# A mixture-of-experts transformer block on one core: GpSimd reads both flags at the head of the experts, SyncE waits for the last landings

## Chip, core and metric

One core of a Trainium2 chip. The metric is the device time of one execution in microseconds; the kernel before has a median of 848.58 us over 3 runs (847.63 to 851.54 us).

## What is computed

One block of a small language-model tower over 4 x 1024 tokens of width 256: embeddings from four bases, attention with 16 heads in which queries, keys and values are the same projection, then eight experts of which each token takes two. Cut to what matters here:

```python
h = tok(x)                                   # softmax(coeff[x]) @ bases * 16 + bias
h = h + attn(layernorm(h), Wv, bv, Wo, bo)   # q = k = v
h = h + ffn(layernorm(h), router, w13, w2)

def ffn(x, router, w13, w2):
    topk_logits, topk_idx = top_k(x @ router, 2)
    weights = softmax(topk_logits)
    x_sort = x[token_ids_sort]               # the 8192 pairs of token and expert, by expert
    gate, up = split(ragged_dot(x_sort, w13, group_sizes))
    out_pairs = ragged_dot(silu(gate) * up, w2, group_sizes)
    return zeros.at[token_ids_sort].add(out_pairs * w_sort[:, None])
```

## The kernel before

The program has five hand-written instruction streams, one for each engine, that meet by semaphores only. `tower` builds them from two stages: `attention` (embedding, attention, router, and a table that puts the 8192 pairs of token and expert into tiles of 128 rows by expert) and `experts`.

In `experts` each tile is gathered by GpSimd with an indirect DMA (`gather`, L1537), turned by a transposing DMA of SyncE (`turn_x`, L1516), multiplied by TensorE with its expert's first matrix (`up`, L1587), passed through ScalarE and VectorE (L1637, L1668 to L1675), turned again (`turn_hidden`, L1521), multiplied with the second matrix (`down`, L1596), copied by ScalarE (L1642), and added to the output by GpSimd with an indirect DMA that accumulates (`scatter`, L1553). GpSimd gathers four tiles ahead, `XBUF`. Scatters count their landings in two semaphores, `y_out0` for even and `y_out1` for odd tiles, 16 for each scatter.

Two flags of one number each are worked out on the way. `more` says that the pairs need the full number of tiles (`ETILES`, 72) or that scatters next to each other could meet in a row; otherwise `USUAL`, 68 tiles, will do and scatters needn't wait for the one right before them. `flag` says that attention has to be done over in a safer way: then all engines meet and go through a second pass of attention and experts. Each engine's program holds code for all cases, and branches over what it doesn't need. `If(c)` is a compare and branch to the end of its body where c doesn't hold.

GpSimd's part of the experts is `gpsimd` (L1535 to L1574). It first gathers four tiles, waits for both flags to be set (`flags_ready`, L1569), loads `more` into a register (L1570) and has two branches one after the other: L1571 for 72 tiles, L1573 for 68. Each is written out in full, and ends with two waits for all landings (L1567). In a branch each gather waits for the weighing and the first product of the tile four before it (L1559, L1560).

The last thing of each engine's program is `again` (L1769): run the first pass, load `flag` (L1771), branch over the second pass (L1772). Behind that the block ends with a DRAIN on each engine and a barrier (both have the line L1782 in the profile): four engines count up a semaphore, GpSimd waits for the four and then releases them. Only GpSimd waits for the landings of the scatters, so only its arrival says that the output has been written.

```python
        def again(eng, run, *programs):
            run(eng)
            needed = eng.value_load(g.flag[0:1, 0:1], min_val=0, max_val=1)
            with eng.If(needed > 0):
                for n, program in enumerate(programs):
                    meet(eng, n + 1)
                    if program is not None:
                        program(eng)
```

Of the kernel before, what the change touches and what calls it, by code (L numbers as in the profile page):

```python
# [58 lines left out]
ETILES = 2 * T // P + E  # L59
ECOLS = ETILES + 2  # L60
USUAL = ETILES - 4
# [1415 lines left out]
def experts(g, out, sem, tmp):  # L1477
# [8 lines left out]
    y_out = [sem("y_out0"), sem("y_out1")]  # L1486
# [45 lines left out]
            turn_x(k, 0)  # L1532
        steps(sp, body)

    def gpsimd(pool):  # L1535
        def gather(j):
            pool.indirect_dma_start(xs_w[:, j % XBUF, :], None, g.xrows,  # L1537
                                    bass.IndirectOffsetOnAxis(g.idx_tok[:, j:j + 1].bitcast(U32), 0),
                                    bounds_check=T - 1, oob_is_err=False).then_inc(xs_in[j % XBUF], 16)

        pool.sem_inc(y_free, XBUF + 1)
        pool.wait_ge(zeroed, 1)
        for j in range(XBUF):
            gather(j)

        def scatter(m, apart):
            if m >= 2:
                pool.wait_ge(y_out[m % 2], 16 * (m // 2))
                pool.sem_inc(y_free, 1)
            if m >= 1 and apart == 1:  # L1550
                pool.wait_ge(y_out[(m - 1) % 2], 16 * ((m - 1) // 2 + 1))
            pool.wait_ge(y_copied, m + 1 + FREE)
            pool.indirect_dma_start(out, bass.IndirectOffsetOnAxis(g.idx_tok[:, m:m + 1].bitcast(U32), 0),  # L1553
                                    y_s[:, m % XBUF, :], None, bounds_check=T + 2 * P - 1, oob_is_err=True,
                                    compute_op=ALU.add).then_inc(y_out[m % 2], 16)

        def run(tiles, apart):
            for j in range(XBUF, tiles):
                pool.wait_ge(weighed, j - XBUF + 1)  # L1559
                pool.wait_ge(up_mm, j - XBUF + 1)  # L1560
                gather(j)
                if j >= XBUF + 3:
                    scatter(j - XBUF - 3, apart)
            for m in range(tiles - XBUF - 3, tiles):
                scatter(m, apart)
            for k in range(2):
                pool.wait_ge(y_out[k], 16 * (tiles // 2))  # L1567

        pool.wait_ge(flags_ready, 2)  # L1569
        more = pool.value_load(g.more[0:1, 0:1], min_val=0, max_val=1)  # L1570
        with pool.If(more > 0):  # L1571
            run(ETILES, 1)
        with pool.If(more < 1):  # L1573
            run(USUAL, 2)  # L1574

    def tensor(pe):
# [83 lines left out]
    def vector(dve):  # L1660
# [27 lines left out]
        steps(dve, body)  # L1688

    return sync, gpsimd, vector, scalar, tensor  # L1690


def tower(nc, ins, out):
    with ExitStack() as whole:
# [3 lines left out]
        made = {}  # L1698
# [6 lines left out]
        g = Parts()  # L1705
# [46 lines left out]
        def both(first, second):  # L1752
            def program(eng):
                first(eng)
                second(eng)
            return program

        sp_a, pool_a, dve_a, act_a, pe_a = attention(g, ins, out, sem, Carve(room[:]), Carve(early), Carve(late), True)
        sp_e, pool_e, dve_e, act_e, pe_e = experts(g, out, sem, Carve(room[:]))
        used = [made[name] for name in made if name != "met" and name not in by_software and not name.startswith("gathered")]  # L1760
        sp_r, dve_r, pe_r = row_maxima(g, sem, Carve(room[:]))
        sp_b, pool_b, dve_b, act_b, pe_b = attention(g, ins, out, sem_again, Carve(room[:]), Carve(early), Carve(late), False)
        sp_f, pool_f, dve_f, act_f, pe_f = experts(g, out, sem_again, Carve(room[:]))

        def meet(eng, n):
            eng.drain().then_inc(met, 1)
            eng.wait_ge(met, 5 * n)

        def again(eng, run, *programs):  # L1769
            run(eng)  # L1770
            needed = eng.value_load(g.flag[0:1, 0:1], min_val=0, max_val=1)  # L1771
            with eng.If(needed > 0):  # L1772
                for n, program in enumerate(programs):
                    meet(eng, n + 1)
                    if program is not None:
                        program(eng)

        def clear(pool):
            for s in used:
# [2 lines left out]
        with nc.Block() as block:  # L1782
            @block.sync
            def _(sp):
                again(sp, both(sp_a, sp_e), None, sp_r, both(sp_b, sp_f))

            @block.gpsimd
            def _(pool):
                again(pool, both(pool_a, pool_e), clear, None, both(pool_b, pool_f))

            @block.vector
            def _(dve):
                again(dve, both(dve_a, dve_e), None, dve_r, both(dve_b, dve_f))

            @block.scalar
            def _(act):
                again(act, both(act_a, act_e), None, None, both(act_b, act_f))

            @block.tensor
            def _(pe):  # L1800
                again(pe, both(pe_a, pe_e), None, pe_r, both(pe_b, pe_f))
# [32 lines left out]
```

## Time and profile before

| | |
|---|---|
| median of 3 runs | 848.58 us (847.63 to 851.54) |
| profiled execution | 847.0 us |
| its span, first to last instruction | 845.2 us |
| busy share of the span: TensorE matmul | 90% |
| busy share: VectorE, ScalarE, GpSimd | 60%, 65%, 43% |
| mean granted TensorE clock | 0.975 |

The busy times count an engine's own instructions. What its sequencer does alone (loads of a register, branches, waits, the DRAIN at a block's end) is not in them; the trace lists it, with an engine's name and a q (POOLq is GpSimd's sequencer), in the views of single lines. POOL is GpSimd, SP SyncE, ACT ScalarE, DVE VectorE, PE TensorE and PEld its weight loads, whose sequencer is PEldq.

### The profile page before, as it was taken

The numbers are of one execution on the slowest core, as the hardware profiler recorded it, in microseconds if no ns is written. First come the engines' busy times: TensorE is split into PE (matmuls) and PEld (weight loads), VectorE is DVE, ScalarE is ACT, GpSimd is POOL, SyncE is SP. The second block draws the span as 40 slices with busy tenths as digits, with TensorE's granted clock in tenths as the row PEclk, the third lists the DMA queues.
The fourth block names the chain that finished last, engine by engine and source line by source line (L and its number), as shares of the span: only waits on it lengthen the run. The fifth ranks groups of instructions, "written<-read, shape, count | busy, mean of one in ns | idle before, by whom it ended". The sixth has DMA issues, their size and how long they took to land.

```text
span 845.2 us, 16619 instructions
## 1 busy us (share of the span) xinstructions
PE 758.7 (90%) x5229; PEld 299.8 (35%) x5280; DVE 505.3 (60%) x1540; ACT 546.0 (65%) x519; POOL 363.6 (43%) x340
## 2 busy tenths in 40 slices
PE   5899999799899999999999997399999999999992
PEld 3222222122232222222222222245555555555551
DVE  8553567456767667775565578855555555555550
ACT  1689999699899999999999995312222222222220
POOL 6771103130652134153203324336666766666742
PEclk9999999899999999999999998699999999999997
DMA  1130101002101110210111026479999998998983
GB/s 41 27 73 1 39 13 38 26 26 76 51 2 51 51 30 23 76 51 14 39 51 43 8 77 85 131 135 161 164 161 160 164 164 158 162 166 144 166 114 44
DMA packets 141353, 67.72 MB, mean 80 GB/s; under 512 B 114817, under 2 KB 136979, under 8 KB 141284
## 3 DMA queue, kind: packets, MB, share of 16 engines
q1 hardware_dynamic: 125252, 49.32, 27.6%
q0 software_dynamic: 16032, 17.55, 13.7%
q8 instruction: 35, 0.57, 0.4%
q14 instruction: 34, 0.28, 0.2%
HBM read 22.52 MB, written 17.56 MB: 47 GB/s over the span
## 4 chain that ended last, share of the span: by engine, by line
PE 65%; DVE 12%; ACT 8%; issue 7%; DMA 5%; another core or an unknown queue 1%; POOL 1%; SPq 0%; POOLq 0%; ACTq 0%; DVEq 0%
PE PS L1587 19%; PE PS L375 18%; PE PS L1596 10%; PE PS L363 9%; ACT shared L835 8%; PE PS L419 2%; DMA slots<-pair_no,room 2%; PE PS L396 2%; PE PS L420 2%; DMA room<-room 1%; DMA room<-xrows,idx_tok 1%; PE PS L468 1%; DVE room L865 1%; DVE room L863 1%
## 5 line engine op out<-in xcount | busy, mean ns | idle before, releaser
L835 ACT ACTIVATE shared<-PS 128x1536 f32<-128x1536 f32 x342 | 464.3, 1548 | 28.8 <-PE PS L363 21.2
L375 PE MATMUL PS<-shared,va 128*32 128x512 f32 x2048 | 274.4, 608 | 3.1 <-DVE room L1355 2.5
L1587 PE MATMUL PS<-w_p,room 128*128 x783 | 182.4, 379 | 2.2 <-DMA room<-room 0.4
L674 POOL DMA_INDIRECT slots<-pair_no,room x60 | 59.6, 993 | 264.4 <-DVE room L1024 250.3
L363 PE MATMUL PS<-room,ak 32*128 32x512 bf16 x1024 | 134.1, 387 | 23.1 <-ACT shared L835 18.0
L1637 ACT ACTIVATE shared<-PS 128x512 f32<-128x512 f32 x68 | 40.6, 597 | 155.7 <-PE PS L1587 155.7
L1553 POOL DMA_INDIRECT out<-room,idx_tok x68 | 110.7, 1628 | 66.0 <-ACT room L1642 40.1
L1668 DVE SCALAR_TENSOR_TENSOR shared<-shared,room,PS 128x512 f32<-128x512 f32 x68 | 50.8, 748 | 123.3 <-ACT shared L1637 123.3
L363 PEld LDWEIGHTS PS<-room,ak 32*128 32x128 bf16 x1024 | 33.1, 91 | 216.8 <-ACT shared L835 173.5
L1587 PEld LDWEIGHTS PS<-w_p,room 128*128 128x128 f16 x816 | 79.9, 98 | 83.5 <-issue 1.2
L1596 PE MATMUL PS<-shared,room 128*128 x816 | 101.3, 273 | 6.7 <-issue 5.3
L1537 POOL DMA_INDIRECT room<-xrows,idx_tok x68 | 72.0, 1058 | 49.1 <-issue 35.5
L1596 PEld LDWEIGHTS PS<-shared,room 128*128 128x128 bf16 x816 | 75.6, 97 | 40.0 <-issue 27.3
L1642 ACT COPY room<-PS 128x256 f32<-128x256 f32 x68 | 25.3, 372 | 60.2 <-PE PS L1596 60.2
L375 PEld LDWEIGHTS PS<-shared,va 128*32 128x32 f32 x2048 | 40.4, 108 | 63.0 <-issue 53.4
L907 DVE COPY room<-PS 128x264 f32<-128x264 f32 x32 | 13.8, 432 | 60.0 <-PE PS L420 59.7
L1675 DVE TENSOR_TENSOR room<-shared,room 128x512 bf16<-128x512 f32 x67 | 46.4, 693 | 2.3
L1673 DVE CAST room<-shared 128x512 bf16<-128x512 f32 x67 | 35.1, 524 | 2.3
L863 DVE CAST room<-PS 128x512 bf16<-128x512 f32 x32 | 22.1, 692 | 23.9 <-remote 17.9
L695 POOL DMA_INDIRECT cw<-coeff,xi x32 | 31.3, 978 | 10.7 <-issue 9.3
L668 POOL TENSOR_TENSOR w_p<-room,w_p 128x1024 bf16<-128x1024 f32 x16 | 34.6, 2164 | 1.4
L874 DVE SCALAR_TENSOR_TENSOR room<-room,part_c 128x512 bf16<-128x512 bf16 x32 | 26.5, 827 | 1.1
(306 smaller groups left out, 622.6 us busy)
## 6 DMA issues: line engine op xcount, KB each, us to landing
room<-w SPq DMA_DIRECT2D x24, 512.0 KB, 4.4
xrows<-room SPq DMA_DIRECT2D x16, 258.0 KB, 3.2
out<-room SPq DMA_DIRECT2D x16, 256.0 KB, 3.4
room<-room SPq DMA_TRANSPOSE x135, 4.2
room<-xrows,idx_tok POOLq DMA_INDIRECT x68, 3.7
out<-room,idx_tok POOLq DMA_INDIRECT x68
slots<-pair_no,room POOLq DMA_INDIRECT x60, 6.3
xT<-xT SPq DMA_DIRECT2D x3, 256.0 KB, 3.7
```

The costliest lines, as they stand in the source:

```text
L363: last = pe.matmul(PS[:, WIDE * (u % BUFS) + i, :], g.ak[r, k0:k0 + P], qf[r, grp % 2, 512 * c:512 * c + 512], start=True, stop=True)
L375: last = pe.matmul(PS[32 * slot:32 * slot + 32, ACC, :], g.va[:, KT * (grp // HG) + kt, c, :], prob[:, (4 * quad + slot) % (RING * WIDE), ...
L674: pool.indirect_dma_start(g.slots, bass.IndirectOffsetOnAxis(pos_i[:, grp % 2, 2 * k + kk:2 * k + kk + 1].bitcast(U32), 0), g.pair_no[:, t ...
L835: act.activation(prob[:, at:at + n, :].rearrange("p n q -> p (n q)"), PS[:, buf:buf + n, :].rearrange("p c q -> p (c q)"), ACT.Exp).then_i ...
L1537: pool.indirect_dma_start(xs_w[:, j % XBUF, :], None, g.xrows, bass.IndirectOffsetOnAxis(g.idx_tok[:, j:j + 1].bitcast(U32), 0), bounds_ch ...
L1553: pool.indirect_dma_start(out, bass.IndirectOffsetOnAxis(g.idx_tok[:, m:m + 1].bitcast(U32), 0), y_s[:, m % XBUF, :], None, bounds_check=T ...
L1587: last = pe.matmul(PS[:, up_bank(k) + half, :], xsT[:, k, 2 * a + c, :], g.w13_p[:, w, c, ds(e, 1), FF * half:FF * half + FF].rearrange("p ...
L1596: last = pe.matmul(PS[:, YB[k % 2], 0:D], hidT[:, k, 4 * a + c, :], g.w2_p[:, w, c, ds(e, 1), :].rearrange("p e d -> p (e d)"), start=n == ...
L1637: act.activation(act_s[:], PS[:, up_bank(k), :], ACT.Silu).then_inc(silu_done, 1)
L1668: dve.scalar_tensor_tensor(hid[:], act_s[:], weight[:, k % 2:k % 2 + 1], PS[:, up_bank(k) + 1, :], ALU.mult, ALU.mult).then_inc(hid_ready, 1)
L1673: dve.tensor_copy(halves[:, k, 0], hid[:]).then_inc(split_step, 1)
L1675: dve.tensor_tensor(halves[:, k, 1], hid[:], halves[:, k, 0], ALU.subtract).then_inc(hid_split, 1)
```

## The change

GpSimd loads `flag` right behind `more`, and adds the two. Where the sum isn't zero it does what it did before, with the landing waits, and the second pass where `flag` asks for it. Where it is zero, it jumps to a branch of its own, which stands last in its program: the 68 tiles, without the waits for all landings at the end. SyncE waits for the landings instead, at the end of its program, behind its branch over the second pass. The other engines' programs are the same; code for 68 tiles now stands three times in GpSimd's.

```diff
-    def gpsimd(pool):
+    def gpsimd(pool, second_pass=None):
...
             for m in range(tiles - XBUF - 3, tiles):
                 scatter(m, apart)
+
+        def landed(tiles):
             for k in range(2):
                 pool.wait_ge(y_out[k], 16 * (tiles // 2))
 
+        def either():
+            with pool.If(more > 0):
+                run(ETILES, 1)
+                landed(ETILES)
+            with pool.If(more < 1):
+                run(USUAL, 2)
+                landed(USUAL)
+
         pool.wait_ge(flags_ready, 2)
         more = pool.value_load(g.more[0:1, 0:1], min_val=0, max_val=1)
-        with pool.If(more > 0):
-            run(ETILES, 1)
-        with pool.If(more < 1):
+        if second_pass is None:
+            either()
+            return
+        needed = pool.value_load(g.flag[0:1, 0:1], min_val=0, max_val=1)
+        unusual = more + needed
+        with pool.If(unusual > 0):
+            either()
+            with pool.If(needed > 0):
+                second_pass(pool)
+        with pool.If(unusual < 1):
             run(USUAL, 2)
...
+        def passes(eng, *programs):
+            for n, program in enumerate(programs):
+                meet(eng, n + 1)
+                if program is not None:
+                    program(eng)
+
         def again(eng, run, *programs):
             run(eng)
             needed = eng.value_load(g.flag[0:1, 0:1], min_val=0, max_val=1)
             with eng.If(needed > 0):
-                for n, program in enumerate(programs):
-                    meet(eng, n + 1)
-                    if program is not None:
-                        program(eng)
+                passes(eng, *programs)
...
             def _(sp):
                 again(sp, both(sp_a, sp_e), None, sp_r, both(sp_b, sp_f))
+                for k in range(2):
+                    sp.wait_ge(made[f"y_out{k}"], 16 * (USUAL // 2))
...
             def _(pool):
-                again(pool, both(pool_a, pool_e), clear, None, both(pool_b, pool_f))
+                pool_a(pool)
+                pool_e(pool, lambda eng: passes(eng, clear, None, both(pool_b, pool_f)))
```

Two places of GpSimd's program show what moves. In the lists a row is an instruction with its line and the semaphores it waits for; plain waits, register moves and the DRAINs are not listed. The first place is the head of the experts, before:

```order
L1537 DMA room<-xrows,idx_tok 128x258 [waits h_stored1,x_stored1,x_stored0,idx_ready,h_stored0,zeroed]
L1537 DMA room<-xrows,idx_tok 128x258 x3
L1570 TENSOR_LOAD more [waits flags_ready]
L1570 ISA x2
L1571 COMPARE_AND_BRANCH
L1537 DMA room<-xrows,idx_tok 128x258 [waits up_mm,weighed] x4
L1553 DMA out<-room,idx_tok 4352x256 [waits y_copied]
```

and in the changed kernel:

```order
L1537 DMA room<-xrows,idx_tok 128x258 [waits h_stored1,x_stored1,x_stored0,idx_ready,h_stored0,zeroed]
L1537 DMA room<-xrows,idx_tok 128x258 x3
L1580 TENSOR_LOAD more [waits flags_ready]
L1580 ISA x2
L1584 TENSOR_LOAD flag
L1584 ISA x2
L1586 REGISTER_ALU
L1586 COMPARE_AND_BRANCH
L1572 COMPARE_AND_BRANCH
L1537 DMA room<-xrows,idx_tok 128x258 [waits up_mm,weighed] x4
```

The load of `flag`, its checks and an addition have come between the load of `more` and the first branch, which now leads to the last branch of the program (L1590).

The second place is the end of GpSimd's program for 68 tiles, before; L1771 and L1772 are `again`, and L1780 is the first of the second pass:

```order
L1553 DMA out<-room,idx_tok 4352x256 [waits y_out0,y_copied]
L1553 DMA out<-room,idx_tok 4352x256 [waits y_out1,y_copied]
L1573 UNCONDITIONAL_BRANCH [waits y_out1,y_out0]
L1771 TENSOR_LOAD flag
L1771 ISA x2
L1772 COMPARE_AND_BRANCH
L1780 ISA [waits met]
```

and in the changed kernel, where these are the last rows of GpSimd's list:

```order
L1553 DMA out<-room,idx_tok 4352x256 [waits y_out1,y_copied]
L1553 DMA out<-room,idx_tok 4352x256 [waits y_out0,y_copied]
L1553 DMA out<-room,idx_tok 4352x256 [waits y_out1,y_copied]
L1553 DMA out<-room,idx_tok 4352x256 [waits y_out0,y_copied]
L1553 DMA out<-room,idx_tok 4352x256 [waits y_out1,y_copied]
L1590 UNCONDITIONAL_BRANCH
```

The waits, the load and the branch behind the last scatter are gone. The waits have come to the end of SyncE's list, here as the difference:

```order
 L1521 DMA_TRANSPOSE room<-room 128x8x128 [waits hid_split] x3
 L1507 UNCONDITIONAL_BRANCH
+L1802 UNCONDITIONAL_BRANCH [waits y_out1,y_out0]
```

SyncE's last row is new: a branch to the end of the block that waits for both semaphores.

## Rows read from the trace of the kernel before

**Rows 1.** The page's first line.

```profile
span 845.2 us, 16619 instructions
```

**Rows 2.** Windows: stretch, length, busy us (x instructions) by engine, clock, DMA share, GB/s.

```profile
core 0: us, PE busy (x) PEld busy (x) DVE busy (x) ACT busy (x) POOL busy (x), PEclk, DMA share, GB/s
...
834.10:845.20 11.10, 0.00 (x0) 0.00 (x0) 0.00 (x0) 0.00 (x0) 0.00 (x0) 0.50 0.14 18
```

**Rows 3.** Timeline, end: start us, length us, engine, line, instruction [idle before <-releaser].

```profile
828.62 1.50 PE L1596 MATMUL PS<-shared,room 128*128 x12 [0.29 <-issue]
...
832.51 1.55 POOL L1553 DMA_INDIRECT out<-room,idx_tok  x1 [1.16 <-DMA out<-room,idx_tok]
```

**Rows 4.** Line 1567: engine, operation, duration ns min/median/max, first and last start us.

```profile
L1567 POOLq EVENT_SEMAPHORE  x1: 17/17/17, 837.4 to 837.4; - x1
```

**Rows 5.** Line 1573.

```profile
L1573 POOLq COMPARE_BRANCH  x2: 41/42/44, 551.4 to 837.5; - x2
```

**Rows 6.** Line 1771, GpSimd's sequencer.

```profile
L1771 POOLq TENSOR_LOAD <-flag x1: 322/322/322, 837.6 to 837.6; - x1
L1771 POOLq FUSED_REGOPS  x1: 178/178/178, 838.0 to 838.0; - x1
```

**Rows 7.** Line 1772.

```profile
L1772 SPq COMPARE_BRANCH  x1: 50/50/50, 823.8 to 823.8; - x1
L1772 DVEq COMPARE_BRANCH  x1: 63/63/63, 826.5 to 826.5; - x1
L1772 ACTq COMPARE_BRANCH  x1: 50/50/50, 830.9 to 830.9; - x1
L1772 PEldq COMPARE_BRANCH  x1: 4414/4414/4414, 834.6 to 834.6; - x1
L1772 POOLq COMPARE_BRANCH  x1: 55/55/55, 838.3 to 838.3; - x1
```

**Rows 8.** Line 1782, the end of the block.

```profile
L1782 POOLq EVENT_SEMAPHORE  x2: 17/17/17, 845.0 to 845.0; - x2
L1782 SPq DRAIN  x1: 62/62/62, 827.3 to 827.3; - x1
L1782 DVEq DRAIN  x1: 69/69/69, 830.1 to 830.1; - x1
L1782 ACTq DRAIN  x1: 80/80/80, 833.9 to 833.9; - x1
L1782 PEldq DRAIN  x1: 66/66/66, 839.1 to 839.1; - x1
L1782 POOLq DRAIN  x1: 3895/3895/3895, 841.0 to 841.0; - x1
...
L1782 PEldq EVENT_SEMAPHORE  x1: 51/51/51, 845.1 to 845.1; - x1
```

**Rows 9.** Line 1507, TensorE's sequencer.

```profile
L1507 PEldq COMPARE_BRANCH  x1: 4354/4354/4354, 829.5 to 829.5; - x1
```

**Rows 10.** Line 1827, the program's start.

```profile
L1827 POOLq DRAIN  x1: 169/169/169, 0.4 to 0.4; - x1
```

**Rows 11.** Line 1570.

```profile
L1570 POOLq TENSOR_LOAD <-more x1: 507/507/507, 547.8 to 547.8; - x1
```

**Rows 12.** Line 1571.

```profile
L1571 POOLq COMPARE_BRANCH  x1: 57/57/57, 548.6 to 548.6; - x1
```

**Rows 13.** Line 1560, from 547 to 560 us.

```profile
L1560 POOLq EVENT_SEMAPHORE  x3: 17/17/17, 553.9 to 559.0; - x3
```

**Rows 14.** Timeline, head of the experts.

```profile
554.71 0.99 POOL L1537 DMA_INDIRECT room<-xrows,idx_tok  x1 [6.63 <-PE PS L1587]
...
558.20 1.19 SPq L1516 DMA_TRANSPOSE room<-room  x1
...
562.38 1.53 PE L1596 MATMUL PS<-shared,room 128*128 x12 [0.79 <-DMA room<-room]
```

## Prediction

> **What bounds the kernel now.** The page gives a span of 845.2 us [rows 1]; the execution itself took 847.0 us, so 1.8 us lie around the span, and the median of the three timed runs, 848.58 us, stands 1.6 us above it. Everything that this change touches lies in two places: the last 11 us, and a few microseconds where GpSimd enters the experts' loop. I read the end first. The table of windows says that from 834.1 us to the end no engine is busy at all [rows 2]: the product matrices, the activations and the scatters are over, and 11.1 us pass on sequencer work, which the engines' busy times don't count. What to see in the timeline is the last row of all, the 68th scatter: it starts at 832.51 us and takes 1.55 us, so it leaves GpSimd at 834.06 us [rows 3].
>
> After that only the views of single lines help, as they list the sequencers' instructions with their start. Followed on GpSimd's queue: the wait for the last landing ends at 837.4 us [rows 4], the second wait sits on the branch of line 1573 at 837.5 us [rows 5], the flag's load starts at 837.6 us and takes 0.32 us, its register work 0.18 us from 838.0 us [rows 6], the branch over the second pass issues at 838.3 us [rows 7], and the next instruction, the DRAIN at the end of the block, starts only at 841.0 us and takes 3.895 us [rows 8], to 844.9 us. Then the barrier: GpSimd gathers the five arrivals at 845.0 us and TensorE's release row ends at 845.15 us [rows 8]. So GpSimd's own chain, 834.1 to 844.9 us, sets the end. After the scatter it consists of 3.3 us of flight of the last scatter, 0.9 us of waits, load and compare, 2.7 us between the branch and the DRAIN, and 3.9 us of DRAIN.
>
> The other four engines arrive earlier: SyncE's DRAIN stands at 827.3 us, VectorE's at 830.1 us, ScalarE's at 833.9 us and TensorE's at 839.1 us [rows 8]. TensorE is the one to watch. Its last matmuls, 1.50 us from 828.62 us on, are over at 830.1 us [rows 3], but its two branches, line 1507 at 829.5 us and line 1772 at 834.6 us, are recorded with 4.354 and 4.414 us [rows 7, 9].
>
> **The change part by part.** *The landing waits leave GpSimd.* Lines 1567 and 1573 cost it 3.3 us from the end of the scatter to 837.4 us. They go to SyncE, which stood at its end-of-block DRAIN from 827.3 us on, waiting for the barrier with nothing queued behind it. Both semaphores are complete at 837.4 us as before, since the scatters before it are not moved. SyncE then has one wait, one branch to the next instruction and a DRAIN of 0.062 us. The branch of line 1573 with the same form took 0.041 us, and its successor started 0.1 us later [rows 5, 6]; from below that is the price, from above it is SyncE's own jump over the second pass, 823.8 to 827.3 us, 3.5 us [rows 7, 8]. I take the lower one, as the target is the next instruction and SyncE has stood there for 10 us: SyncE arrives at 837.7 us (upper end 841.0 us).
>
> *The flag's load and the branch over the second pass leave GpSimd's end.* 0.7 us (837.6 to 838.3 us) and 2.7 us (838.3 to 841.0 us) go. What is left behind the last scatter is the end of the new usual branch, which stands last in GpSimd's program with the DRAIN directly behind it. For a step to the next instruction the price is again 0.1 us or less [rows 5]; the upper end is a fetch as the one removed, 2.7 us, or TensorE's 4.4 us [rows 7]. I take nothing.
>
> Here a rule can be held against the rows. The rows show that a compare and branch is recorded with 0.05 us, but that 2.7 to 3.5 us pass to the next instruction where it jumps over the second pass [rows 7, 8]. The Trainium skill (Advanced Engine Details and Errata, Control Flow Timing) gives about 108 ns for a compare and branch. By that figure, an estimate, the jump is worth 0.1 us, the other 2.6 us would stay at the end of GpSimd's chain as something else, and the gain would be 4.3 us instead of 5.7 us. The rows decide for 2.7 us here.
>
> *The DRAIN of 3.9 us stays*, and is moved forward. It does no work that a row names, and by its start 3.6 us after the last landing it had nothing in flight to wait for. The only other DRAIN of GpSimd, at the program's start, took 0.169 us [rows 10]; that is the lower bound. The upper one: it can't do its 3.9 us before the scatter has landed, and so ends at 837.4 + 3.9 = 841.3 us. I take 3.9 us from the end of the scatter, 834.1 + 3.9 = 838.0 us, as the one row at this place cost that with nothing in flight.
>
> *The head.* GpSimd reads both flags before it chooses. Now it loads `more` at 547.8 us [rows 11], branches at 548.6 us [rows 12] and, after a jump over the long branch, is at line 1573 at 551.4 us [rows 5]; the first wait for TensorE's first tile ends at 553.9 us [rows 13]. So it waits there for 2.4 us. New are the second load with its register work and one addition, 0.7 us by the tail's own rows (837.6 to 838.3 us) [rows 6, 7], and the jump now leads over more code: both branches and the second pass. The jump in the table took 2.8 us (548.6 to 551.4 us) and the one over the second pass 2.7 us, so I see no dependence on length; TensorE's 4.4 us is the dearest. GpSimd arrives at 552.2 us (upper end 553.8 us): before 553.9 us either way. Cost nothing; the cover is the wait for tile 0. Without it, a late fifth gather would delay the transpose that SyncE starts at 558.20 us, and TensorE already waits 0.79 us for that one [rows 14]: from there on it would count in full. The branch code itself, its waits and order of gathers and scatters between head and tail, is the same as before.
>
> *Sum.* Arrivals at the last barrier: SyncE 837.7, GpSimd 838.0, TensorE 839.1 + 0.07 = 839.2 us. TensorE becomes the last one, by its two branches, which the change leaves alone. The end moves from 844.9 to 839.2 us, with the same 0.25 us of barrier behind it: **5.7 us** off, 847.0 to 841.3 us for the profiled execution and 848.58 to **842.9 us** for the median. That is 0.67%; about 0.5%, 4.2 us, is what a measurement of this kernel can tell from no change.
>
> **The rivals.**
> - *The DRAIN waits for the landing.* GpSimd's DRAIN then can't finish before 841.3 us, it stays the last arrival and the gain is 844.9 - 841.3 = 3.6 us: 845.0 us. For it: 3.9 us is far above the 0.17 us at the start, so the scatters have left it something to do. Against it: it took 3.9 us although all had landed. The Trainium skill (DMA: Bandwidth & Descriptors, SWDGE vs HWDGE vs iDMA) says that GpSimd appends descriptors to a ring which the DMA engines drain afterwards; no run here shows whether DRAIN waits for that ring. Chance 0.16.
> - *A fetch is left at GpSimd's end.* The step to the DRAIN costs 2.7 us after all: 834.1 + 2.7 + 3.9 = 840.7 us, a gain of 4.2 us, 844.4 us. For it: each engine's step to the DRAIN over the second pass cost 2.7 us or more. Against it: the target is now the next instruction. Chance 0.10.
> - *SyncE takes GpSimd's place.* Its branch behind the wait costs 3.5 us: 841.0 us, a gain of 3.9 us, 844.7 us. Against it, its code has been standing ready for 10 us. Chance 0.04.
> - *The change does nothing that lasts:* one of the flags is set, so that GpSimd takes the old branch. Against it: 68 scatters are the short table, and the branch at 838.3 us jumped. Chance 0.02, 848.6 us.
> - *Slower:* the new long jump at the head. Place: between line 1586 and line 1590, before the fifth gather. Up to 2.8 + 1.7 = 4.5 us it is hidden; beyond that each microsecond delays TensorE. From 10.2 us on it eats the gain; four times the dearest row, 17.6 us, would give 848.6 - 5.7 + 13.1 = 856.0 us. Nothing in the rows takes that long. Chance 0.04.
>
> **How the numbers follow.** The forecast has the remaining 0.64, and its time is 842.9 us. Its own spread is that of the runs: from the profiled execution's 847.0 us the same sum gives 841.3 us. The range reaches from 841.0 us to 846.0 us, which takes in the rivals of 844.4, 844.7 and 845.0 us with a microsecond of scatter, and leaves out the last two and the tails. Faster by over 0.5%: 0.85 of the forecast (its 0.67% is close to the bound), half of the fetch, a third of SyncE's case and a quarter of the DRAIN's, together 0.64; slower 0.04; the rest, 0.32, within 0.5%.
>
> **What would show it.** In the profile of the changed kernel: GpSimd's flag load next to that of `more` near 548 us, its first wait for TensorE's tile still ending at 553.9 us; no TENSOR_LOAD on GpSimd after the last scatter; its DRAIN starting near 834 us with 3.9 us; a wait on SyncE ending 3.3 us after the last scatter and a DRAIN of SyncE right behind it; TensorE's DRAIN the last of the five, 0.25 us before the end. I am wrong if GpSimd's DRAIN ends after TensorE's, whether by length (first rival) or by a late start (second), or if SyncE's DRAIN does.

## The result, and the profile after

The changed kernel takes 839.92 us in the median of 7 runs (838.44 to 844.11 us), the kernel before 847.63 us in 7 runs of its own (844.66 to 851.54 us). The ratio is 0.9917, with a 95% interval of 0.989 to 0.9944: 7.0 us faster, between 4.7 and 9.3 us. The profiled execution took 839.87 us. It is faster by more than the 0.5% that can be told from no change, as forecast, but the median lies 1.1 us under the range's low end of 841.0 us.

The end first. The timeline of the changed kernel ends with the 68th scatter, which answers to [rows 3]:

```profile
831.66 1.55 POOL L1553 DMA_INDIRECT out<-room,idx_tok  x1 [1.03 <-DMA out<-room,idx_tok]
```

It starts at 831.66 us; the span ends at 838.05 us. So 6.4 us lie behind its start, where it was 12.6 us before (832.51 to 845.15 us). The view of line 1802, the end of the block in the new numbering, answers to [rows 8]; the columns are engine, operation, duration in ns (min/median/max), first and last start:

```profile
L1802 POOLq EVENT_SEMAPHORE  x2: 17/17/17, 837.9 to 837.9; - x2
L1802 DVEq DRAIN  x1: 70/70/70, 828.6 to 828.6; - x1
L1802 POOLq DRAIN  x1: 5635/5635/5635, 831.4 to 831.4; - x1
L1802 ACTq DRAIN  x1: 81/81/81, 832.7 to 832.7; - x1
L1802 SPq COMPARE_BRANCH  x1: 38/38/38, 835.9 to 835.9; - x1
L1802 SPq DRAIN  x1: 13/13/13, 836.0 to 836.0; - x1
L1802 PEldq DRAIN  x1: 66/66/66, 837.8 to 837.8; - x1
...
L1802 PEldq EVENT_SEMAPHORE  x1: 51/51/51, 838.0 to 838.0; - x1
```

The reader is to see who arrives last. SyncE's DRAIN is at 836.0 us. GpSimd's is recorded from 831.4 us for 5.635 us, so it ends at 837.07 us. TensorE's ends at 837.83 us, and 0.2 us later all is over. TensorE is now the one that sets the end, by its two branches. Here they are, with SyncE's wait for the last landing, in the views of lines 1507, 1795 and 1807, which answer to [rows 9], [rows 7] and [rows 4]:

```profile
L1507 PEldq COMPARE_BRANCH  x1: 3802/3802/3802, 828.6 to 828.6; - x1
```

```profile
L1795 SPq COMPARE_BRANCH  x1: 50/50/50, 822.5 to 822.5; - x1
...
L1795 PEldq COMPARE_BRANCH  x1: 4602/4602/4602, 833.1 to 833.1; - x1
```

```profile
L1807 SPq EVENT_SEMAPHORE  x1: 17/17/17, 835.8 to 835.8; - x1
```

At the head, the views of lines 1584, 1586, 1590 and 1560 answer to [rows 6], [rows 12], [rows 5] and [rows 13]:

```profile
L1584 POOLq TENSOR_LOAD <-flag x1: 301/301/301, 546.5 to 546.5; - x1
```

```profile
L1586 POOLq COMPARE_BRANCH  x1: 57/57/57, 547.2 to 547.2; - x1
```

```profile
L1590 POOLq COMPARE_BRANCH  x1: 44/44/44, 550.1 to 550.1; - x1
```

```profile
L1560 POOLq EVENT_SEMAPHORE  x4: 17/17/17, 551.5 to 559.3; - x4
```

The new load is at 546.5 us, the long jump leaves at 547.2 us and has arrived at 550.1 us, and the wait for TensorE's first tile ends at 551.5 us. 1.5 us of waiting are left of 2.4 us (550.07 to 551.54 us): the head is still covered.

Of the 7.1 us between the ends of the two spans (845.15 and 838.05 us), the tail has 6.25 us. The other 0.85 us is in when the last scatter starts. `more` was loaded at 547.8 us before and at 545.7 us now, 2.1 us earlier, with the same program up to there; from there to the last scatter it took 284.7 us before and 286.0 us now.

### The profile page after: what moved, and what is told of

Same layout as the page of the kernel before. It is cut to its first block, busy times and chain, and to the rows that moved or that the text cites. A ratio compares the mean times of both kernels' runs of the same rounds, so it can differ in the third digit from the quotient of the medians.

```text
span 838.0 us, 16619 instructions
## 1 busy us (share of the span) xinstructions
PE 757.0 (90%) x5229; PEld 299.1 (36%) x5280; DVE 505.8 (60%) x1540; ACT 546.1 (65%) x519; POOL 364.3 (43%) x340
## 4 chain that ended last, share of the span: by engine, by line
PE 67%; DVE 10%; ACT 8%; issue 7%; DMA 5%; POOL 1%; another core or an unknown queue 1%; POOLq 0%; SPq 0%; ACTq 0%; DVEq 0%
PE PS L1604 20%; PE PS L375 19%; PE PS L1613 11%; PE PS L363 9%; ACT shared L835 8%; PE PS L419 2%; DMA slots<-pair_no,room 2%; PE PS L396 2%; PE PS L420 2%; PE PS L468 1%; DVE room L865 1%; DMA room<-room 1%; DVE room L863 1%; POOL cw L695 1%
```

## Experiments

In what follows S is the start of the last scatter of the same profile, and a tail is the time from S to the end of the span. The edits are against the changed kernel; that of the landing waits alone is against the kernel before.

**Spread.** The kernel before against itself, with no edit.

> The kernel before, unchanged, timed against itself. The sum of the prediction gave 5.7 us, the measured ratio gives 7.0 us (4.7 to 9.3 us), and the profiled spans differ by 7.2 us, of which the tail behind the last scatter's start has 6.2 us. Theory: what is beyond the tail is the spread of executions, so that this ratio lies within 0.997 to 1.003 with single times several us apart. Rival: the times of one kernel agree to a microsecond and the change has a second gain ahead of the tail; then single times here lie within 1 us.

Measured: ratio 0.9996 (0.9967 to 1.0024); its 12 times lie between 844.4 and 852.34 us, and the 35 times of the kernel before that it was set against between 844.28 and 854.04 us, with a median of 847.08 us. So one kernel's times lie up to 10 us apart, and a median of three, as the 848.58 us that the prediction started from, can lie 1.5 us from that of 35.

The granted TensorE clock goes with this spread. Of the 91 runs of the kernel before that were timed beside the experiments, the 43 with a mean clock of 0.975 or more have a median of 846.07 us, and the 28 with 0.971 or less one of 850.87 us. The profiles show one place of it. In all 14 of them TensorE is busy for only 0.6 to 2.2 us from 160 to 165 us, and the clock falls to the lower of its two levels, 1.2 GHz, around then. From 172 to 179 us it stands at 1.00 in twelve profiles, and at 0.52 in two. Those two, the flags alone and the second profile of the change below, load `more` at 550.5 and 549.8 us, the twelve at 545.6 to 547.8 us.

**The changed kernel, twice more**, no edit.

> The changed kernel once more. Theory: the gain is the tail's 5.7 to 6.3 us, a ratio of 0.9926 to 0.9933, and the stretch from the load of the first flag to the last scatter is no shorter than the 284.7 us of before. Rival (a second gain ahead of the tail): a ratio of 0.9915 or less, and again about 2 us less up to the load of the first flag, at 545.7 us where it was 547.8 us.

> The changed kernel a third time, on another occasion. Theory (the gain is the tail's 5.7 to 6.3 us and the rest is spread): ratio 0.9926 to 0.9933 within an interval of 0.0025 to each side, and a median of 841 to 842 us where that of before is 847 us. Rival (a second gain ahead of the tail): ratio of 0.9915 or less.

Measured: 0.9925 (0.9902 to 0.9949), median 840.96 us of 12, and 0.9909 (0.988 to 0.9938), median 840.43 us of 6. In these two profiles `more` was loaded at 549.8 and 546.3 us, and it took 285.9 and 286.2 us from there to the last scatter. The start of the loads thus falls on either side of the 547.8 us of before, and the stretch behind it is no shorter: nothing shows a gain ahead of the tail. The tails of the two are 6.6 and 7.15 us long, so the three profiles of the change give a gain of 6.25, 6.0 and 5.5 us at the tail, ratios of 0.9926 to 0.9935. All three measured ratios are a little below that, with intervals that hold it; whether the last microsecond is real stays open.

**One part alone: the landing waits to SyncE.** GpSimd keeps the flag's load and the jump behind the last scatter.

```diff
-            for k in range(2):
+            for k in range(2 if wait or tiles > USUAL else 0):
                 pool.wait_ge(y_out[k], 16 * (tiles // 2))
...
                 again(sp, both(sp_a, sp_e), None, sp_r, both(sp_b, sp_f))
+                landed(sp)
...
-                again(pool, both(pool_a, pool_e), clear, None, both(pool_b, pool_f))
+                again(pool, both(pool_a, lambda eng: pool_e(eng, False)), clear, None, both(pool_b, pool_f))
```

> One part alone: SyncE waits for the landings, while GpSimd still loads the flag and jumps over the second pass behind the last scatter. With S for the last scatter's start (the end was S + 12.6 us before, S + 6.4 us with the change). Theory (the DRAIN takes 3.9 us from the later of its start and the scatter's end, and GpSimd's sequencer runs ahead of the scatter): flag load at S - 0.2 us, jump at S + 0.5 us, DRAIN S + 3.2 to S + 7.1 us, just behind TensorE's at S + 6.2 to 6.6 us, end at S + 7.4 us: 5.2 us faster than before, ratio 0.994. Rival (the DRAIN waits for the landing at S + 4.1 to 4.9 us and then takes 3.9 us): end at S + 8.3 to 9.0 us, 3.6 to 4.3 us faster, ratio 0.995 to 0.996.

Measured: 0.9944 (0.9924 to 0.9963). The timeline and the views of lines 1772, 1780 (SyncE's wait) and 1787 (the block's end) of that run:

```profile
832.26 1.55 POOL L1553 DMA_INDIRECT out<-room,idx_tok  x1 [1.20 <-DMA out<-room,idx_tok]
```

```profile
L1772 POOLq COMPARE_BRANCH  x1: 53/53/53, 832.6 to 832.6; - x1
L1772 PEldq COMPARE_BRANCH  x1: 4974/4974/4974, 834.3 to 834.3; - x1
```

```profile
L1780 SPq EVENT_SEMAPHORE  x1: 17/17/17, 837.7 to 837.7; - x1
```

```profile
L1787 POOLq DRAIN  x1: 3895/3895/3895, 835.2 to 835.2; - x1
...
L1787 PEldq DRAIN  x1: 65/65/65, 839.3 to 839.3; - x1
```

GpSimd's jump leaves 0.4 us after the scatter's start, while the scatter still runs, and the DRAIN starts 2.9 us after that same start and takes 3.895 us, to 839.1 us, 1.4 us behind the landing. The rival, landing plus 3.9 us, would have been 841.6 us. TensorE's DRAIN is the last, at 839.3 us. So in this profile the waits alone bring most of the tail's gain, 5.26 of 6.25 us: without them the sequencer runs ahead of the scatter, and load and jump hide under it and its flight.

**The other part alone: the flags at the head**, with GpSimd waiting for the landings in its usual branch.

```diff
             run(USUAL, 2)
+            landed(USUAL)
...
-                for k in range(2):
-                    sp.wait_ge(made[f"y_out{k}"], 16 * (USUAL // 2))
```

> The other part alone: both flags read at the head and the usual branch last in GpSimd's program, but GpSimd itself waits for the landings there. Theory: wait until S + 4.1 to 4.9 us, DRAIN 0.2 us later for 3.9 us, end at S + 8.5 to 9.2 us, 3.4 to 4.1 us faster than before, ratio 0.9955. If a fetch were left between the last scatter and the DRAIN, 2.7 us more: 0.7 to 1.4 us faster. With the run that has the waits moved alone: the two gains don't add up (5.2 + 3.7 us against 5.7 to 6.2 us), as TensorE's arrival caps them.

Measured: 0.9946 (0.9921 to 0.997). From the views of lines 1569 (the wait) and 1803 (the block's end):

```profile
L1569 POOLq EVENT_SEMAPHORE  x1: 17/17/17, 839.9 to 839.9; - x1
```

```profile
L1803 POOLq DRAIN  x1: 3833/3833/3833, 840.1 to 840.1; - x1
L1803 PEldq DRAIN  x1: 65/65/65, 841.2 to 841.2; - x1
```

The wait ends at 839.9 us, and the DRAIN starts 0.2 us later: the step to it needs no fetch. It takes 3.833 us, with TensorE's 2.7 us ahead of its end. The tail is 9.25 us long (S at 834.93 us), 3.4 us less than before, which is the load and the jump. The parts' gains at the tail, 12.64 - 7.38 = 5.26 us and 3.4 us, don't add up to the 6.25 us of both. Two things see to that: once the waits are gone, load and jump run beside the scatter and its flight, and TensorE's arrival caps what is left. The two ratios can't be told apart.

**The long jump behind the last scatter instead of at the head.** GpSimd's two branches change places.

```diff
+        with pool.If(unusual < 1):
+            run(USUAL, 2)
         with pool.If(unusual > 0):
             either()
             with pool.If(needed > 0):
                 second_pass(pool)
-        with pool.If(unusual < 1):
-            run(USUAL, 2)
```

> The changed kernel with GpSimd's two branches in the other order: the usual one first, so that the long jump stands behind the last scatter and none at the head. Theory (GpSimd's sequencer is done with the last scatter 0.2 us before it starts, so the jump runs beside it): jump at S - 0.2 us, DRAIN from S + 2.5 us to the later of S + 6.4 us and 1.26 us behind the landing, TensorE's DRAIN at S + 6.2 to 6.6 us, end at S + 6.7 us: within 0.5 us of the changed kernel, ratio 0.9925. Rival (the jump starts when the scatter has ended, as the second rival of the prediction had it): DRAIN from S + 4.3 to S + 8.2 us, end at S + 8.4 us, 2 us slower than the change, ratio 0.995. At the head GpSimd waits for the first tile 2.9 us longer than with the change, at no gain.

Measured: 0.9945 (0.9919 to 0.9971). From the timeline and the views of lines 1588 and 1802:

```profile
832.36 1.55 POOL L1553 DMA_INDIRECT out<-room,idx_tok  x1 [1.21 <-DMA out<-room,idx_tok]
```

```profile
L1588 POOLq COMPARE_BRANCH  x1: 53/53/53, 832.1 to 832.1; - x1
```

```profile
L1802 POOLq DRAIN  x1: 3899/3899/3899, 835.0 to 835.0; - x1
...
L1802 PEldq DRAIN  x1: 60/60/60, 839.0 to 839.0; - x1
```

The jump leaves at 832.1 us, before the scatter starts, and costs GpSimd 2.9 us to 835.0 us, of which 1.1 us lie behind the scatter's end at 833.91 us. GpSimd's DRAIN ends at 838.9 us and TensorE's starts at 839.0 us. The tail is 6.9 us, inside the 6.4 to 7.15 us of the change's three profiles: a fetch left at GpSimd's end, the second rival, would have cost the tail next to nothing. The ratio doesn't decide it, as its interval holds both 0.9925 and the rival's 0.995.

**The head made dearer**: eight more loads of the flag.

```diff
+        for _ in range(8):
+            pool.value_load(g.flag[0:1, 0:1], min_val=0, max_val=1)
         unusual = more + needed
```

> The changed kernel with eight more loads of the flag at the head, 0.56 us each by the changed kernel's rows (546.49 to 547.06 us), 4.5 us in all. GpSimd stood at its branch 1.47 us ahead of TensorE's first tile (550.07 to 551.54 us). Theory (the head is covered up to that and counts in full behind it): the fifth gather 3.0 us later, of which SyncE's own work covers 0.7 us, and TensorE's first product of the second matrix 2.3 us later; 4 us faster than before, ratio 0.995. Rival (GpSimd gathers four tiles ahead, so that TensorE never sees it): no difference from the change, ratio 0.9925.

Measured: 0.9975 (0.9945 to 1.0006), about 4 us slower than the change by the ratios. GpSimd arrived at its branch at 555.9 us, 0.1 us before its wait for TensorE's first tile ended, so the cover was used up. The fifth gather started 10.15 us behind the load of `more`, where the three profiles of the change have 6.6 to 7.2 us, and TensorE's first product of the second matrix 16.03 us behind it, where the other thirteen profiles have 14.2 to 15.5 us. The last scatter started 288.2 us behind it, 2.1 to 2.4 us later than in the change. From its first tile up to that product TensorE was busy for 10.5 of 13.0 us, against 10.5 of 11.7 us in the change's first profile, and from there the clock stands at 0.53 from 562.7 to 566.3 us, where the change has 1.00. The head does count once its cover is gone; whether by these 2 us or by the 4 us of the ratios, the interval doesn't say.

**GpSimd's DRAIN by itself.** First a second one behind the last scatter:

```diff
             run(USUAL, 2)
+            pool.drain()
```

> The changed kernel with one more DRAIN on GpSimd behind the last scatter. In the runs so far GpSimd's DRAIN took 3.83 to 3.90 us where it began after or near the landing, and ended 1.26 us behind the landing where it began 4.4 to 5.1 us ahead of it. With S for the last scatter's start, landing at S + 4.1 to 5.4 us. Theory A (every DRAIN costs 3.9 us by itself): the first ends at S + 5.4 to 6.7 us, the second 3.9 us later, the end at S + 9.6 to 10.9 us. Theory B (the 3.9 us clear up after the scatters and gathers, once): the second takes 0.2 us as at the program's start, and the end stays at S + 6.4 to 7 us, set by TensorE.

From the views of lines 1592 and 1803 of that run:

```profile
L1592 POOLq DRAIN  x1: 5613/5613/5613, 830.0 to 830.0; - x1
```

```profile
L1803 POOLq DRAIN  x1: 47/47/47, 835.6 to 835.6; - x1
```

The first ends 5.4 us behind S, and the second takes 0.047 us: the 3.9 us are owed once. Then an early one, ahead of the last seven scatters, in the run in which GpSimd waits for the landings itself:

```diff
                     scatter(j - XBUF - 3, apart)
+            pool.drain()
             for m in range(tiles - XBUF - 3, tiles):
```

> The run in which GpSimd reads the flags at the head and waits for the landings itself, with one more DRAIN on GpSimd ahead of its last seven scatters. Without it the last DRAIN took 3.83 us behind the landing. Theory A (the time is that of clearing up what GpSimd has issued since the last DRAIN, 68 gathers and 68 scatters, 0.028 us each): the last DRAIN takes 0.2 to 0.5 us, and the end comes at S + 5.6 us or so by GpSimd, at S + 6.4 us by TensorE (S: the last scatter's start). Theory B (the first DRAIN behind any scatter costs 3.9 us whatever the number): 3.8 to 3.9 us again, end at S + 9.2 us. In both the early DRAIN itself takes 3.9 us or more and holds the scatters after it up by 2 us or so, which the slack of the last tiles should take.

```profile
L1564 POOLq DRAIN  x1: 5591/5591/5591, 810.2 to 810.2; - x1
```

```profile
L1804 POOLq DRAIN  x1: 625/625/625, 838.1 to 838.1; - x1
```

These are the views of its lines 1564 (the early DRAIN, 5.591 us at 810.2 us) and 1804: the last DRAIN takes 0.625 us in place of 3.833 us. (The two runs with one more DRAIN were timed once each, 838.07 and 841.75 us.) So the time grows with what GpSimd has issued since the last DRAIN, though not in proportion: seven scatters owe 0.6 us, the 136 gathers and scatters of the experts, with the attention's indirect DMAs before them, 3.8 us. Which of these count, and how, no run separates.

**TensorE's branches made one.** TensorE loads the flag where it waits for its first tile, and has one branch on the sum of the flags.

```diff
         pe.wait_ge(w_lo, 2 * E)
+        needed = None if second_pass is None else pe.value_load(g.flag[0:1, 0:1], min_val=0, max_val=1)
...
+        unusual = more + needed
+        with eng.If(unusual > 0):
+            longer()
+            with eng.If(needed > 0):
+                second_pass(eng)
...
-                again(pe, both(pe_a, pe_e), None, pe_r, both(pe_b, pe_f))
+                pe_a(pe)
+                pe_e(pe, lambda eng: passes(eng, None, pe_r, both(pe_b, pe_f)))
```

> The changed kernel, and TensorE too loads the flag at the head of the experts and has one branch, on the sum of the flags, over the longer table and the second pass, instead of two with a load between. Theory (TensorE is the last at the barrier by its two branches): its DRAIN comes 4.9 us earlier, at about S + 1.3 us, and GpSimd's becomes the last, 1.26 us behind the landing: end at S + 5.6 to 6.9 us, 0 to 0.8 us faster than the change by the landing, ratio 0.992. Rival (the new load and the code's new place cost TensorE at the head): TensorE's first product of the second matrix later by 0.5 us and no gain.

Measured: 0.9948 (0.9924 to 0.9971). From the timeline and the views of lines 1813 and 1818 (SyncE's wait):

```profile
834.40 1.55 POOL L1563 DMA_INDIRECT out<-room,idx_tok  x1 [1.31 <-DMA out<-room,idx_tok]
```

```profile
L1813 POOLq DRAIN  x1: 6496/6496/6496, 834.2 to 834.2; - x1
L1813 PEldq DRAIN  x1: 73/73/73, 835.8 to 835.8; - x1
```

```profile
L1818 SPq EVENT_SEMAPHORE  x1: 17/17/17, 839.4 to 839.4; - x1
```

TensorE's DRAIN is at S + 1.4 us now, and GpSimd's, to 840.7 us, is the last, 1.3 us behind the landing at 839.4 us. The end stays at S + 6.5 us, as the landing, at S + 5.0 us, is what it follows now. No gain shows in the ratio. Whether the new load costs something at the head, as the rival has it, stays open: the first product of the second matrix came 15.5 us behind `more` and the last scatter 287.8 us, where the change has 14.2 to 15.0 us and 285.9 to 286.2 us, but the run below with the same edit and an early DRAIN has 14.3 and 286.0 us.

**The early DRAIN with and without TensorE's one branch**; the edits are those above.

> The changed kernel with the early DRAIN alone, TensorE's two branches as they were. Theory (both GpSimd's DRAIN and TensorE's branches have to go before the end moves): GpSimd's last DRAIN ends 0.3 us behind the landing, at S + 4.4 to 5.7 us, TensorE's at S + 5.9 to 6.9 us sets the end at S + 6.2 to 7.2 us as with the change: ratio 0.9915 to 0.9925. Rival (the early DRAIN brings the gain by itself): end at S + 5.5 us, ratio 0.988 to 0.989.

> The changed kernel with TensorE's one branch and with the early DRAIN. Theory A: GpSimd's last DRAIN ends 0.3 to 0.5 us behind the landing (S + 4 to 5.4 us) instead of 1.26 us, end at S + 4.8 to 6 us, up to 1 us faster than the change. Theory B: as with the one branch alone, the later of S + 5.4 us and 1.26 us behind the landing. If the early DRAIN delays the last scatters, S itself is up to 2 us later and the gain is lost.

Measured: the early DRAIN alone 0.995 (0.9925 to 0.9976), both together 0.9873 (0.9849 to 0.9898), with a median of 838.25 us where the change has 840.43 us beside it. With the early DRAIN alone GpSimd is done at S + 4.0 us, 0.3 us behind the landing, and TensorE, with its DRAIN done at S + 5.7 us, is the last, as the theory had it, if 0.2 us sooner than its range. The ratio, against 0.9915 to 0.9925 forecast, is no better than the change's, and no run shows why. Its last scatter started 286.9 us behind the load of `more` (285.9 to 286.2 us in the change), but the two other runs with the early DRAIN have 286.2 and 286.0 us, so that this is not shown to be the early DRAIN's doing. With both, from the timeline and the views of lines 1814 and 1819 (SyncE's wait):

```profile
831.68 1.55 POOL L1563 DMA_INDIRECT out<-room,idx_tok  x1 [0.94 <-DMA out<-room,idx_tok]
```

```profile
L1814 POOLq DRAIN  x1: 5423/5423/5423, 831.5 to 831.5; - x1
...
L1814 PEldq DRAIN  x1: 73/73/73, 833.2 to 833.2; - x1
...
L1814 SPq DRAIN  x1: 13/13/13, 836.8 to 836.8; - x1
```

```profile
L1819 SPq EVENT_SEMAPHORE  x1: 17/17/17, 836.6 to 836.6; - x1
```

The landing is seen at 836.6 us, SyncE's DRAIN follows at 836.8 us and GpSimd's ends at 836.9 us; the tail is 5.4 us. All six times of this version (837.09 to 839.43 us) lie under all six of the change beside it (839.68 to 844.93 us); the change's 19 other times go down to 838.34 us. Its ratio is the lowest of all versions that have one.

## Why the prediction was right and where it was wrong

**Right: who sets the end.** GpSimd's DRAIN came to end ahead of TensorE's arrival, its load and jump having gone to the head and its waits to SyncE, and TensorE became the last, as forecast. In the three profiles of the changed kernel TensorE's DRAIN ended at S + 6.2, 6.4 and 6.9 us, and GpSimd's 0.8, 0.2 and 0.3 us ahead of it. SyncE's arrival was forecast 0.3 us behind the landing; it came 0.2 us behind it (835.8 to 836.0 us).

**Right: the head costs nothing.** GpSimd was to stand at its branch 1.7 us ahead of TensorE's first tile, and did 1.5 us ahead (1.8 and 1.3 us in the two later profiles). The long jump took 2.9 us over all that code (547.2 to 550.1 us), as long as the shorter one before (548.6 to 551.4 us). The view of DMA has one packet on an instruction queue, of 0.01 MB, in each of these two stretches. The Trainium skill (Runtime: NRT & Kernel Launch, Instruction fetch mechanics) says that a taken branch whose target isn't at hand makes the sequencer fetch it before it can go on. By that rule the place of the target counts and not the length of the jump, and the rows agree: 2.5 to 3.1 us in GpSimd's long jumps over all profiles, 0.2 us where the target is the next instruction.

**Wrong in part: the DRAIN "from the end of the scatter".** The forecast let it end 3.9 us after the scatter, at S + 5.45 us. The profile after has S + 5.41 us, but the second profile of the same kernel S + 6.17 us. Its rows, the last scatter, the DRAIN and SyncE's wait for the landing:

```profile
835.67 1.55 POOL L1553 DMA_INDIRECT out<-room,idx_tok  x1 [0.81 <-DMA out<-room,idx_tok]
```

```profile
L1802 POOLq DRAIN  x1: 6391/6391/6391, 835.4 to 835.4; - x1
```

```profile
L1807 SPq EVENT_SEMAPHORE  x1: 17/17/17, 840.6 to 840.6; - x1
```

Behind S, in us, for the runs without an early DRAIN:

| run | DRAIN starts | landing | DRAIN ends |
|---|---|---|---|
| before | 8.50 | 4.90 | 12.40 |
| before, second | 8.56 | 5.01 | 12.45 |
| flags alone | 5.19 | 4.96 | 9.02 |
| waits alone | 2.94 | 5.41 | 6.84 |
| usual branch first | 2.66 | 4.83 | 6.56 |
| two DRAINs, the first | -0.22 | 3.95 | 5.39 |
| change, first | -0.22 | 4.15 | 5.41 |
| head dearer | -0.22 | 4.70 | 5.96 |
| change, second | -0.22 | 4.90 | 6.17 |
| TensorE's one branch | -0.22 | 5.01 | 6.27 |
| change, third | -0.22 | 5.36 | 6.63 |

All eleven ends are, within 0.07 us, the later of two times: 3.9 us after the DRAIN's start or the scatter's end (S + 1.55 us), and 1.26 us after the landing. The last four rows show the second of the two: their landings differ by 0.66 us and their ends by as much. So GpSimd's DRAIN does wait for the landing, as the first rival had it, but most of its own work runs beside the flight, so that it is 1.26 us late and not 3.9 us. Had TensorE not stood behind it, this would have cost the forecast up to 1.2 us. That TensorE did, by 0.2 to 0.8 us, was luck.

**Wrong in size: TensorE's arrival.** The sum left it at 839.2 us, S + 6.65 us. In the first profile it came at S + 6.17 us, since its two branches took 3.80 and 4.60 us in place of 4.35 and 4.41 us, and the first of them started 3.1 us ahead of S in place of 3.0 us. That is the 0.5 us by which the tail's gain was 6.25 us and not 5.7 us. The other two profiles have S + 6.39 and S + 6.93 us, so that over the three the term was 0.15 us too high.

**Wrong: the sum's start and its spread, and with them the range.** The step that failed is "Its own spread is that of the runs: from the profiled execution's 847.0 us the same sum gives 841.3 us". It takes 848.58 us, a median of three, for the kernel's time, and 1.6 us, one profiled execution's distance from it, for the spread; so the low end came to 841.0 us. What the runs showed instead: single times of the kernel before lie from 842.8 to 854.0 us, its medians on five occasions are 847.08, 847.24, 847.63, 847.82 and 849.03 us, and the start of the experts falls between 545.6 and 550.5 us in the profiles. A range for a time would have had to add this spread below the sum too.

From the forecast's 842.9 us to 839.92 us are 3.0 us. The start has 0.95 us of them, as the seven runs of the kernel before beside the change gave 847.63 us. TensorE's arrival has 0.5 us by the first profile, and 0.2 us by the mean of the three. What remains, 1.5 to 1.9 us, has no term that a run shows: the two medians are 7.7 us apart where the ratio of the same runs gives 7.0 us, from 4.7 to 9.3 us, and the tails 5.5 to 6.25 us. It may be spread or a gain ahead of the tail, and stays open. The ratio of the forecast, 842.9 to 848.58 or 0.9933, lies inside the measured interval.

**The rivals.** The one with a fetch at GpSimd's end is answered by the flags alone (0.2 us from wait to DRAIN) and by the exchanged branches (1.8 of the jump's 2.9 us hidden under the scatter, the rest beside its flight); that of SyncE by its row (0.2 us); that of a flag that is set by the jump at the head, which goes to the usual branch; the one that ends slower by the jump's 2.9 us. The run with the dearer head shows that the place the slower rival named does count: a fifth gather 3.4 us later than in the change's first profile went with some 4 us by the ratios, with a wide interval.

## What to carry to other kernels

Behind the last instruction that the engines' busy times count, read the sequencers' rows: here they held 11 us of waits, jumps and DRAINs that no busy time shows. A wait at the end of a program belongs on an engine with nothing behind it, above all away from GpSimd, whose sequencer otherwise runs ahead of its transfers and hides loads and jumps under them. The end moves only as far as the next arrival at the barrier, so list all five before costing one; and state a forecast of a small gain as a ratio, with the spread of the times in the range and the granted clock beside each time.

## What the runs showed of the hardware that was not expected

- GpSimd's DRAIN took 3.83 to 3.90 us when first called after all gathers and scatters, also with nothing in flight, 0.6 us after seven scatters, and 0.047 us right behind another DRAIN. It doesn't end before the last landing: 1.26 us behind it with all of them owed, 0.31 us behind it with an early DRAIN (836.57 to 836.88 us, and S + 3.72 to S + 4.03 us). The Trainium skill (DMA: Bandwidth & Descriptors, SWDGE vs HWDGE vs iDMA) has GpSimd append descriptors to a ring that the DMA engines drain; a DRAIN that clears up this ring would fit, but no run here shows what it does.
- The sequencer of GpSimd is 0.2 us ahead of a scatter's start when it is done with it: the record of its DRAIN starts at S - 0.2 us, so that the 4.3 to 6.8 us in those rows are mostly the scatter and its flight.
- TensorE's long branch over the second pass took 4.08 to 4.97 us in the twelve profiles that have it. Between profiles of one and the same program it differed by 0.2 us (4.41 and 4.58 us before; 4.60, 4.51 and 4.71 us with the change); what sets it wasn't tested.
